# Key weights in two transfers, query planes zeroed together, and four key pieces ahead of the transposes of x

## The diff under test

Four edits, all in the prologue. (1) The key half of `Wkv` is loaded in two transfers of 256 columns each, with a semaphore each, both ahead of the bias columns in ScalarE's queue. (2) GpSimd zeroes `q_lo` right after `q_hi`, ahead of its wait for the variance. (3) TensorE makes the key pieces 2 and 3 ahead of the transposes of xn. (4) ScalarE drains the key pieces 2 and 3 ahead of copying the transposed xn out.

```diff
-        wkv_loaded = [sem(f"wkv_loaded{n}") for n in range(2)]
+        wkv_loaded = [sem(f"wkv_loaded{n}") for n in range(3)]
...
             nc.gpsimd.memset(flat5(q_hi), 0.0).then_inc(q_zero, 1)
+            nc.gpsimd.memset(flat5(q_lo), 0.0).then_inc(q_zero, 1)
 
             pool.wait_ge(var_first, B)
             nc.gpsimd.tensor_tensor(rstd[:], var_eps[:], minus_half[:], ALU.pow).then_inc(rstd_first, 1)
-            nc.gpsimd.memset(flat5(q_lo), 0.0).then_inc(q_zero, 1)
...
-            act.dma_start(wkv_raw[:, :, 0:E], weight(xWkv)[:, :, 0:E]).then_inc(wkv_loaded[0], 16)
+            w_cols = (slice(0, 2 * P), slice(2 * P, E), slice(E, 2 * E))
+            for n in range(2):
+                act.dma_start(wkv_raw[:, :, w_cols[n]], weight(xWkv)[:, :, w_cols[n]]).then_inc(wkv_loaded[n], 16)
...
-            act.dma_start(wkv_raw[:, :, E:], weight(xWkv)[:, :, E:]).then_inc(wkv_loaded[1], 16)
+            act.dma_start(wkv_raw[:, :, w_cols[2]], weight(xWkv)[:, :, w_cols[2]]).then_inc(wkv_loaded[2], 16)
...
-                act.wait_ge(wkv_loaded[n // C], 16)
+                act.wait_ge(wkv_loaded[min(n // 2, 2)], 16)
...
-            for m in range(2):
+            for m in range(C):
                 split_K(m, 0, proj[m % 2], C + m + 1)
             for b in range(B):
                 act.wait_ge(xT_done, b + 1)
                 nc.scalar.activation(xnT[:, :, b], score[b][:].rearrange("p (c q) -> p c q", c=C),
                                      ACT.Copy).then_inc(xT_out, 1)
-            for m in range(2, C):
-                split_K(m, 0, proj[m % 2], C + m + 1)
...
-            for m in range(2):
+            for m in range(C):
                 first_keys(m)
             for b in range(B):
                 pe.wait_ge(xn_ready, b + 1)
                 for c in range(C):
                     ins = nc.tensor.transpose(score[b][:, c * P:(c + 1) * P], xn[:, b, c * P:(c + 1) * P], ident[:])
                 ins.then_inc(xT_done, 1)
-            for m in range(2, C):
-                first_keys(m)
```

## What the kernel has to compute

```python
x = x + xattn(layernorm(x), ctx)         # the change is in the start of this one
x = x + attn(layernorm(x))               # 4 local heads, 12 linear-attention heads
x = x + ffn(layernorm(x))                # FP6 block quantisation of rows and weight

def xattn(input, encoded_features):
    q = (input @ Wq + bq).reshape(b, tq, H, D).transpose(0, 2, 1, 3)
    kv = (encoded_features @ Wkv + bkv).reshape(b, tk, 2, H, D).transpose(2, 0, 3, 1, 4)
    k, v = kv[0], kv[1]
    scores = einsum('bhqd,bhkd->bhqk', q, k) / sqrt(D)
    attn = softmax(scores, axis=2)
    out = einsum('bhqk,bhkd->bhqd', attn, v)
    return out.transpose(0, 2, 1, 3).reshape(b, tq, H * D) @ Wo + bo
```

## Where the time went without the edit

| | |
|---|---|
| time, median of 3 | 399.89 us (399.76 to 399.96) |
| profiled execution: its span | 396.8 us |
| TensorE matmul busy | 370.9 us, 93% |
| VectorE busy | 264.5 us, 67% |
| ScalarE busy | 271.0 us, 68% |
| GpSimd busy | 54.4 us, 14% |

### Its profile

How to read it: one execution, slowest core, us unless ns; L and a number is a source line. 1 busy time by engine, 2 the same in 40 slices (tenths; PEclk the granted TensorE clock), 3 DMA queues, 4 the chain that set the end, 5 groups by cost and what they waited for, 6 DMA issues and landing times.

```text
span 396.8 us, 7972 instructions
## 1 busy us (share of the span) xinstructions
PE 370.9 (93%) x2771; PEld 293.8 (74%) x2771; DVE 264.5 (67%) x449; ACT 271.0 (68%) x1173; POOL 54.4 (14%) x58
## 2 busy tenths in 40 slices
PE   7679999999999999999999999999998997999946
PEld 6468788888888888888888888888886684545322
DVE  1865857778656776786676679756688562544891
ACT  2346759879888987888798889878899795231000
POOL 4350001111201211111111012111112121100310
PEclk9969999999999999999999999999999999999969
DMA  7930300011002000200110020003000830000001
GB/s 291 356 148 0 106 2 1 2 63 47 0 2 107 2 0 0 106 0 0 54 51 0 0 106 0 0 0 106 1 2 2 291 134 2 0 1 2 0 0 53
DMA packets 8116, 20.19 MB, mean 51 GB/s; under 512 B 1440, under 2 KB 1440, under 8 KB 7072
## 3 DMA queue, kind: packets, MB, share of 16 engines
q1 hardware_dynamic: 5984, 17.83, 12.6%
q10 hardware_dynamic: 2112, 2.10, 1.6%
HBM read 19.40 MB, written 0.52 MB: 50 GB/s over the span
## 4 chain that ended last, share of the span: by engine, by line
PE 78%; DVE 10%; ACT 5%; issue 4%; POOL 2%; DVEq 0%; POOLq 0%; ACTq 0%
PE score L661 8%; PE proj L584 8%; PE proj L585 7%; PE proj L586 7%; PE att L646 7%; PE proj L574 7%; PE proj L575 7%; PE proj L576 7%; PE score L662 7%; ACT ex L483 3%; PE proj L565 3%; PE score L624 2%; PE score L827 1%; PE proj L737 1%; DVE xn L849 1%
## 5 line engine op out<-in xcount | busy, mean ns | idle before, releaser
L483 ACT ACTIVATE ex<-score,negmax 128x128 f32<-128x128 f32 x512 | 181.8, 379 | 42.3 <-DVE negmax L959 41.1
L959 DVE TENSOR_REDUCE negmax<-score 128x4 f32<-128x512 f32 x128 | 87.8, 688 | 63.1 <-PE score L662 62.3
L483 ACT ACTIVATION_READ_ACCUMULATOR ex<-score,negmax 128x1 f32 x512 | 110.5, 217 | 0.0
L661 PE MATMUL score<-q_hi,kT 128*128 128x256 f32 x256 | 71.1, 303 | 0.0
L372 POOL TENSOR_TENSOR vn<-v,rsums 128x512 f32<-128x512 f32 x31 | 32.8, 1058 | 263.6 <-DVE rsums L964 263.6
L662 PE MATMUL score<-q_lo,kT 128*128 128x256 f32 x256 | 65.4, 281 | 0.0
L574 PE MATMUL proj<-ctxT_hi,wkv_hi 128*128 128x512 f32 x128 | 52.0, 406 | 3.4 <-DVE ctxT_lo L900 2.6
L435 ACT ACTIVATE kT<-proj,bk_col 64x512 fp32r<-64x512 f32 x64 | 44.0, 687 | 16.3 <-PE proj L576 10.4
L661 PEld LDWEIGHTS score<-q_hi,kT 128*128 128x128 f32 x256 | 48.2, 188 | 8.7 <-issue 6.2
L909 DVE SCALAR_TENSOR_TENSOR kT<-proj,bk_col,kT 64x512 fp32r<-64x512 f32 x64 | 48.0, 750 | 6.3 <-ACT kT L435 4.6
L575 PE MATMUL proj<-ctxT_lo,wkv_hi 128*128 128x512 f32 x128 | 51.5, 403 | 0.0
(11 more groups left out here) (172 smaller groups left out, 428.2 us busy)
## 6 DMA issues: line engine op xcount, KB each, us to landing
raw<-in_ctx SPq DMA_DIRECT2D x8, 1024.0 KB, 4.8
ex<-in_L_xattn_Wkv ACTq DMA_DIRECT2D x2, 1024.0 KB, 16.4
v<-in_L_xattn_Wq SPq DMA_DIRECT2D x1, 1024.0 KB, 11.5
fw<-in_L_ffn_weight SPq DMA_DIRECT2D x1, 1024.0 KB, 16.1
raw<-in_L_xattn_Wo SPq DMA_DIRECT2D x1, 1024.0 KB, 5.4
over_wkv<-in_L_attn_Wq SPq DMA_DIRECT2D x1, 1024.0 KB, 5.3
over_wkv<-in_L_attn_Wk SPq DMA_DIRECT2D x1, 1024.0 KB, 7.8
over_wkv<-in_L_attn_Wv SPq DMA_DIRECT2D x1, 1024.0 KB, 10.3
```

Source lines behind the costliest of these rows:

```text
L483: ins = nc.scalar.activation(ex[:, t % 2, h], score[m][:, j * TQ:(j + 1) * TQ], ACT.Exp, bias=negmax[:, m, j:j + 1], accum_out=sums[:, t % ...
L661: nc.tensor.matmul(heads, kT[:, b, m, pair, k], q_hi[:, b, m, pair], start=True, stop=False)
L959: nc.vector.tensor_reduce(negmax[:, m], score[m][:].rearrange("p (j q) -> p j q", j=HG), AX.X, ALU.max, negate=True).then_inc(maxed, 1)
```

## Expected

The prediction took bk_col's landing to decide the prologue, with TensorE bounding everything behind the query projection. Projection 1.3 us later at full clock, 3.6 if the clock falls; it put 2.1 us: 402.0 us, range 399.5 to 404.3.

## Timing with the edit

The kernel needs nearly the same time, 0.47% more.

The changed kernel takes 400.33 us (median of 19 runs, 399.06 to 402.13), the kernel before 398.80 us in the runs beside them (median of 19, 397.01 to 399.96). The ratio is 1.0047, with a 95% interval of 1.0032 to 1.0062: slower by about 1.9 us, of 1.3 to 2.5; the two medians are 1.53 apart. The profiled executions have spans of 398.0 and 396.8 us, a difference of 1.2.

A forecast was written before the change was run, and what follows sets the result against it.

The forecast's parts named there:

- bk_col lands later, and gates the third key piece: Prologue: more packets ahead of bk_col land it about 3 us later, at 22.3; key piece 2 starts at 24.5, not 23.28.
- faster case: Prologue: bk_col lands at 19.3 as before, piece 2 starts at 21.5, projection at 29.7; 398.2 us; chance of faster 0.24.
- main line: Prologue: bk_col decides, landing at 22.3; query projection starts near 32.7, 1.3 us later; chance of slower 0.63.
- The longer issue on ScalarE's queue: Prologue: the fifth issue may stall longer than the fourth's 5.15 us, delaying ScalarE's first copies, but inside the bk_col wait.
- Pieces 2 and 3 at full clock: Prologue, TensorE: 24 matmuls of 0.234 us take 5.6 us and end at 30.1.
- one of two cases: Prologue clock: full, projection 1.3 us later; or falling again in the wait, 3.6 us later.
- Late transposes leave ScalarE's last drain and copies bare: Prologue end: ScalarE drains piece 3 (1.4 us) and copies xnT (1.1 us) before the query projection, near 32.7.
- xn without the memset beside it: Prologue, VectorE: without the q_lo memset beside xn's two instructions, which took 4.16 us, VectorE gains about 2 us.
- The half key weights landing earlier than 11.06 us: Prologue, weight load: half of the key weights should land earlier than 11.06 us.

## Review

### Why the prediction was right

The main cause of the measured +0.47% is two parts of the change that each cost more than half a per cent, against one that gains 0.8%. The early memset of `q_lo` alone gave 0.9917 of the time before. Late transposes of xn alone gave 1.0071, and on top of the early memset they cost 0.72%. Splitting the transfer on top of the early memset cost 0.81% (0.9998 against 0.9917). With all three the kernel is at 1.0047. In the traces the late transposes leave 2.75 us between the last key matmul and the query projection, and the two transfers bring bk_col, which the third key piece waits for, 1.9 us later. The single effects sum to about +0.7%; with intervals of about 0.3% each way that is not set apart from 0.47%. What the memset gains beside the other two was not measured.

- **bk_col lands later, and gates the third key piece: the mechanism right, the size too big.** The prediction said that twice as many packets ahead of bk_col, the 2 KB bias column, would move it from 19.3 to 22.3 us. It landed at 21.2, 1.9 later and not 3, and piece 2 started at 23.68, not at 24.5; the drain between them took 2.48 us, not 2.2, as VectorE's two instructions, 1.52 us, end it from 22.02 on. The 19.3 was one draw: with the key half in one transfer bk_col landed at 18.17 to 19.30 in four traces, with two transfers at 21.20 to 21.34 in three. ScalarE's queue went from 2112 to 2640 packets with the same bytes, which is in line with queues that take turns. But the issue of bk_col also began 0.56 us later (2.43 against 1.87) and lasted 3.46 us against 0.53, and no run tells the two apart. By the section "Queues, rings and completion order" of DMA: Bandwidth & Descriptors in the Trainium skill, each DMA engine goes round the queues that have work packet by packet; the trace is in line with that, with 18.8 us from issue to landing in place of 17.4, though no run shows that a packet there is one of those that the profile counts. That bk_col is the gate was shown by moving the value half's issue off ScalarE's start: ScalarE began 3.7 us earlier, piece 2 started at 23.76 all the same, and the kernel took 1.0106 of the time before. When bk_col came on the other queue the kernel fell to 0.9985, but there ScalarE's last issue was 2.0 us shorter too.
- **In the kernel before, bk_col was not the gate.** The prediction let ScalarE's wait for it decide and compared with a start of piece 2 at 23.28. That start was set by xn, which ended at 21.6 beside the memset of `q_lo`: with the late transposes alone bk_col landed at 18.17, and piece 2 still started at 23.30. So the early memset hands the gate to bk_col; what a later landing costs was measured only beside the early memset. The prediction named the wait for xn in its faster case and left it out of its main line.
- **The longer issue on ScalarE's queue is hidden in that wait: right.** The fifth issue took 3.89 us and not more than 5.15, but the fourth took 3.46 ahead of it. Together they held ScalarE's first copy back from 8.90 to 11.13 us. In the trace this even helped: the half clock (granted clock 0.50) fell behind the first wait, on the 14 matmuls from 14.3 to 20.1 us, where TensorE would have waited for bk_col anyway. With the value half's issue moved, the half clock fell on piece 2 after 6.36 us of idle time, and the projection started at 34.27 in place of 32.10.
- **Pieces 2 and 3 at full clock, 5.6 us: right as one of two cases**, 5.67, against 8.13 before. The prediction priced both clocks and gave no reason for the full one, so that it came is luck.
- **Late transposes leave ScalarE's last drain and copies bare: right, and nearly the size.** Predicted 2.6 us from the last key matmul to the projection, measured 2.75, of which TensorE idles 1.72. This idle time is 1.72 us in every kernel with the late order, and none in those with the early one. Between pieces 1 and 2 the transposes had been free, as they stood in the wait for the drain of piece 0.
- **xn without the memset beside it, about 2 us: too small.** The two instructions fell from 4.16 to 1.00 us, 3.2 us, and the memset alone was worth 0.8%. In the trace of before, one xn instruction took 3.71 us in place of 0.55, about the 3.51 of the `q_lo` memset that had started 0.08 us ahead of it. The section "SBUF: two separate sides" of SBUF — State Buffer in the Trainium skill says that GpSimd shares a pair of ports with some instructions of VectorE's, and that the one that starts first holds it for its whole instruction; the trace agrees, as the wait has the length of the memset and is gone with it.
- **The half key weights landing earlier than 11.06 us: right, and without effect.** In the changed kernel ScalarE was still issuing transfers and never waited for weights. With the value half's issue moved it took the first part at 9.47 us, and nothing was won by it.
- **The sum.** The prediction gave 1.3 us later at the projection if the clock stays up and 3.6 if not, and put 2.1 between them. The trace has 0.69 us there: from 32.7 to 32.10, with the landing 1.1 us early, the drain 0.28 longer, pieces 2 and 3 0.07 and the last stretch 0.15 longer. The times have about 1.9 us (1.3 to 2.5). Of this 0.6 is the prologue's lag at attention and 0.57 the clock in the FFN, in the two profiled executions; the rest is spread over executions that no trace shows, and stays open. So the close match of the 2.1 with the times is in part luck; the term that was mis-sized most is the landing of bk_col. The 402.0 us itself was 1.7 above the 400.33 measured, 1.1 of it from the start at 399.89, the median of three runs, where 19 gave 398.80.

### What to carry to other kernels

A transfer of 2 KB can gate a prologue when it stands behind large ones while the DMA engines are saturated: before splitting a large transfer, count the packets that come to stand ahead of the small ones, and try the small ones on another queue. Work that sat in the wait for another engine was free here, and moving it behind the last busy stretch made it and its copies cost in full. Find what is waited for last before and after the edit; here a memset held that place before, and bk_col after. Test the parts of a joint edit one by one: here one part alone would have made the kernel 0.8% faster, and the other two turned that into a loss.

### What the runs showed of the hardware

The granted clock fell in one execution and not in another after the same stretch. In attention, TensorE has 1.05 us of work in 3.00 us at one place. The first fence is the kernel before; the second is the kernel with the early memset alone, some 4.7 us earlier in its span, with the same instructions:

```profile
297.70:300.70 3.00, 1.05 (x33) 0.85 (x33) 2.90 (x6) 2.95 (x12) 1.05 (x1) 1.00 0.00 0
300.70:303.70 3.00, 3.00 (x19) 2.56 (x16) 2.93 (x6) 2.94 (x17) 0.00 (x0) 1.00 0.00 0
```

```profile
293.00:296.00 3.00, 1.05 (x33) 0.85 (x33) 2.90 (x6) 2.95 (x12) 1.05 (x1) 1.00 0.00 0
296.00:299.00 3.00, 3.00 (x13) 2.55 (x10) 2.93 (x6) 2.94 (x17) 0.00 (x0) 0.51 0.00 0
```

The second ran at half clock for the next 3 us and lost 1.5 of its 4.7 us lead there, by the issue times of the weights `Wo` (268.11 and 263.39) and `Wq` (308.00 and 304.82). Four of the eight traces have such a stretch late in attention. It is in line with the spread of the times, 397.01 to 399.96 us for the kernel before. Differences under 1.5 us between two single traces of this kernel therefore say little beyond the stretch in which they arise.

An issue on ScalarE's queue can hold the engine for microseconds right behind other issues: 5.15 us for the fourth issue of the kernel before, 3.46 and 3.89 for the fourth and fifth of the changed one. Made at 13.66 us and not at 5.92, the fifth took 0.37.
